# A layer's attention tail rewritten with four score banks and woven into the first expert groups, with unread products on TensorE

## The diff under test

Half 15 is taken out of the common loop on TensorE, VectorE and GpSimd. Its three parts use score banks 2 and 3, then 0 and 1, then 2 and 3, and so its first two score products are issued one behind the other. The output projection of batch 7 goes head pair by head pair, and waits for each pair's gated output alone. The first two experts' eight groups are issued in the order of `FIRST`, and the steps of batch 7 (sum of squares, transpose, router; on VectorE the residual sum, layernorm and choice) stand between them. `keep_busy` makes products that no one reads: four of 256 columns in half 15, and 34 of 512 columns: 13 in the boundary to layer 1, 4, 1 and 1 in the tail of layer 1's last batch, 4, 1, 1 and 9 around the last router of layer 1 and ahead of its experts. Expert 1's weights are split (`high`, `low`) before the attention.

```diff
@@ -493,10 +495,18 @@
                     link_pool.end(LOOPED // 4)
                 if eng is nc.vector:
                     link.end(LOOPED // 4)
-            for n in (12, 13, 14, 15):
+            for n in (12, 13, 14):
                 half(n, U_p1[n], 0, n, n // 2, n % 2, n // 2 % 2, n)
 
         LINKS = 26
+
+        FIRST = ((0, 0), (0, 1), (0, 2), (1, 1), (1, 0), (0, 3), (1, 2), (1, 3))
+
+        def use(x, g):
+
+            if isinstance(x, int) and (x, g) in ((1, 1), (0, 3)):
+                return 2 - x
+            return 2 * x + g // 2
 
...
@@ -583,13 +593,14 @@
                 sp.dma_start(expert_rows[bass.ds(n * rows, rows), :].rearrange("(j p) w -> p j w", p=P),
                              FILL[:, :, :].bitcast(F32)).then_inc(s_fill, 16)
             run_halves(sp, half)
+            half(15, U_p1[15], 0, 15, 7, 1, 1, 15)
 
 
...
@@ -745,13 +756,19 @@
             unused = FILL[:, :, D + 1:D + 2].rearrange("p j o -> p (j o)")
             nc.gpsimd.iota(unused, [[P, ROWS // P // HALVES]], base=2 * TOKENS, channel_multiplier=1).then_inc(s_fill_row, 1)
             low(0, 0)
+            low(1, 1)
             run_halves(pool, half)
+            mask(45, 1, 0)
+            batch_deviations(1, 6, 0)
+            sum_squares(14, 0)
+            mask(46, 0, 1)
+            pool.wait_ge(s_fill, 16 * 15)
+            nc.gpsimd.tensor_tensor(unused, unused, STEP[:, :].to_broadcast([P, ROWS // P // HALVES]), ALU.add).then_inc(s_fill_row, 1)
+            mask(47, 1, 2)
             sum_squares(15, 1)
             root_mean_squares(16, U_p1[16], 0, 1)
             batch_deviations(1, 7, 1)
 
-
-            low(1, 1)
 
             pool.wait_ge(x_done, B)
             nc.gpsimd.memset(CT[:, :, :, :], 0.0).then_inc(s_ct0, 1)
...
@@ -1008,19 +1027,18 @@
                 projections(-1, U_p1[-1], 0, 0, names)
             decays(0, 0, 0, 0, 0, 16, 0)
             high(0, 0, 16)
+            high(1, 1, 16)
             run_halves(act, half)
-            mean_squares(16, U_p1[16], 0, 1)
-            modulate(0, 16, U_p1[16], 0, 7, 1)
-            router_exp(16, U_p1[16], 0, 1)
+            half(15, U_p1[15], 0, 15, 7, 1, 1, 15)
...
 
-            expert(0, 0, 16, 0)
+            for n, (x, g) in enumerate(FIRST):
+                gate_step(x, g, x == 0)
+                if n == 0:
+                    mean_squares(16, U_p1[16], 0, 1)
+                if n == 2:
+                    modulate(0, 16, U_p1[16], 0, 7, 1)
+                if n == 4:
+                    router_exp(16, U_p1[16], 0, 1)
+                if n == 5:
+                    high(2, 0, 32)
             act.wait_ge(s_wl_raw, 32)
             nc.scalar.activation(WLH[:, :, :], WLR[:, :, :], ACT.Copy).then_inc(s_wl_hi, 1)
             with act.Fori(0, E0 // 2 - 1) as i:
-                expert(2 * i + 1, 1, 16 * i + 32, 1)
                 expert(2 * i + 2, 0, 16 * i + 32, 1)
-            expert(E0 - 1, 1, 16 * (E0 // 2 + 1), E0 - 1)
+                expert(2 * i + 3, 1, 16 * i + 48, 1)
             expert(E0, 0, 0, E0)
             act_boundary(2)
...
@@ -1243,9 +1269,11 @@
...
+                    dve.wait_ge(filled[4], n + (base1[4] + 1))
+                else:
+                    dve.wait_ge(sq_done, 2 * n + 2)
                 for k in range(2):
+                    if last and k == 1:
+                        dve.wait_ge(sq_done, 2 * n + 1)
                     nc.vector.scalar_tensor_tensor(
                         OT[:, hh, 2 * k:2 * k + 2, :].rearrange("p m t -> p (m t)"),
                         TO[:, hh, 2 * k:2 * k + 2, :].rearrange("p m t -> p (m t)"), 1.0, bank[4 + k][:, :],
...
@@ -1378,34 +1412,33 @@
             nc.vector.scalar_tensor_tensor(gs, gs, 1.0, ga, ALU.subtract, ALU.mult).then_inc(s_gates, 1)
             dve.wait_ge(s_nout, 16)
             run_halves(dve, half)
+            batch_statistics(1, 6, 0)
+            weigh(15, 1, 0)
+            gate_outputs(14, 0)
+            batch_normed(1, 6, 0)
+            weigh(15, 1, 1, 0, base1[0])
+            weigh(15, 1, 2, 2, base1[2] + 46)
+            batch_low(15, U_p1[15], 0, 6, 0)
             gate_outputs(15, 1)
-            add_attention(16, U_p1[16], 0, 7, 1)
-
+            batch_route(15, U_p1[15], 0, 6, 0)
+            batch_choose(6, 0)
             nc.vector.memset(COMB[:, :, 0:1], 1.0)
-            batch_statistics(1, 7, 1)
-            batch_choose(6, 0)
-            batch_normed(1, 7, 1)
-            batch_low(16, U_p1[16], 0, 7, 1)
-            batch_route(16, U_p1[16], 0, 7, 1)
-            batch_choose(7, 1)
...
 
                 k = g % 2
-                dve.wait_ge(emptied[k], 2 * x + (base2[k] + g // 2 + 1))
-                dve.wait_ge(filled[2 + k], 2 * x + (base2[2 + k] + g // 2 + 1))
+                dve.wait_ge(emptied[k], use(x, g) + (base2[k] + 1))
+                dve.wait_ge(filled[2 + k], use(x, g) + (base2[2 + k] + 1))
                 if at_least or g >= 2:
 
-                    dve.wait_ge(filled[4 + k], 2 * x + (base2[4 + k] + g // 2))
+                    dve.wait_ge(filled[4 + k], use(x, g) + base2[4 + k])
                 nc.vector.tensor_tensor(HB[:, k, :], SIL[:, k, :], bank[2 + k][:, :], ALU.mult).then_inc(emptied[2 + k], 1)
 
-            def expert(x, at_least):
+            def expert(x):
                 for g in range(NG):
-                    hidden(x, g, at_least)
-                    if g == 0 and at_least == 0:
-                        continue
-                    if at_least == 0 or (at_least == 1 and g == 0):
-                        first_expert((g - 1) % NG)
-                    elif g:
-                        add_expert(x, g - 1, base2, at_least)
+                    hidden(x, g, 2)
+                    if g:
+                        add_expert(x, g - 1, base2, 2)
                     else:
-                        add_expert(x - 1, NG - 1, base2, at_least - 1)
-
-            expert(0, 0)
-            expert(1, 1)
+                        add_expert(x - 1, NG - 1, base2, 2)
+
+            hidden(0, 0, 0)
+            hidden(0, 1, 0)
+            add_attention(16, U_p1[16], 0, 7, 1)
+            batch_statistics(1, 7, 1)
+            hidden(0, 2, 0)
+            first_expert(0)
+            batch_normed(1, 7, 1)
+            hidden(1, 1, 1)
+            first_expert(1)
+            batch_low(16, U_p1[16], 0, 7, 1)
+            first_expert(2)
+            hidden(1, 0, 1)
+            dve.wait_ge(s_comb, B - 1)
+            add_expert(1, 1, base2, 1)
+            batch_route(16, U_p1[16], 0, 7, 1)
+            hidden(0, 3, 1)
+            add_expert(1, 0, base2, 1)
+            batch_choose(7, 1)
+            hidden(1, 2, 1)
+            first_expert(3)
+            hidden(1, 3, 1)
+            add_expert(1, 2, base2, 1)
+            dve.wait_ge(s_comb, B)
             with dve.Fori(0, (E0 - 2) // 2) as i:
-                expert(2 * i + 2, 2)
-                expert(2 * i + 3, 2)
-            expert(E0, 2)
+                expert(2 * i + 2)
+                expert(2 * i + 3)
+            expert(E0)
             add_expert(E0, NG - 1, base2, 1)
             boundary(2, lambda g: combine(g, g + 1, B + g + 1))
 
...
@@ -1659,6 +1709,13 @@
...
 
+            def keep_busy(U, k, n, rows=None):
+
+                pe.wait_ge(emptied[k], U.base[k])
+                rows = WLR[:, 0, :] if rows is None else rows
+                for _ in range(n):
+                    mm(bank[k][:, 0:rows.shape[1]], IDN[:, :], rows, True, True)
+
...
@@ -1677,6 +1734,8 @@
                 U = U_b[k]
                 for g in range(NG + 1):
                     if g < NG:
+                        if k == 2:
+                            keep_busy(U_p3[-1], 7, 2 if g else 7)
                         pe.wait_ge(s_xh, BEFORE[k] + g + 1)
                         b_ = open_bank(U, ("tr", g))
...
-                        a = mm(bank[k][:, D * t:D * t + D], OT[:, j // 4, j % 4, P * t:P * t + P], WOR[:, j, :],
-                               j == 0, j == HT0 - 1)
+                        if j % 2 == 0:
+                            pe.wait_ge(emptied[4 + j // 2 % 2], HALVES - 1 + j // 4 + base1[4 + j // 2 % 2])
+                        for t in range(TT):
+                            a = mm(bank[k][:, D * t:D * t + D], OT[:, j // 4, j % 4, P * t:P * t + P], WOR[:, j, :],
+                                   j == 0 and t == 0, j == HT0 - 1, skip_group_check=True)
+                else:
+                    for t in range(TT):
+                        for j in range(HT0):
+                            a = mm(bank[k][:, D * t:D * t + D], OT[:, j // 4, j % 4, P * t:P * t + P], WOR[:, j, :],
+                                   j == 0, j == HT0 - 1)
                 a.then_inc(filled[k], 1)
 
...
             run_halves(pe, half)
-            for k in range(2):
-                pe.wait_ge(emptied[4 + k], HALVES + base1[4 + k])
+            U = U_p1[15]
+            tr, rt = U.bank((15, "tr")), U.bank((15, "rt"))
+            pe.wait_ge(emptied[tr], U.before(15, tr))
```

(166 more changed lines are left out.)

## The computation

```python
# layer 0
h = layernorm(x) * (1 + ca) + sa
q, k, v = h @ Wq.T, h @ Wk.T, h @ Wv.T                 # 16 heads of 64
log_decay = -softplus(h @ Wd.T + bd)
k = k * sigmoid(h @ Wg.T)
out = gla_scan(q, k, v, log_decay)   # s = exp(g_t) s + k_t^T v_t ; o_t = q_t s
out = out * rsqrt(mean(out * out, -1) + eps) * norm_w
x = x + ga * ((out * sigmoid(h @ Wog.T)) @ Wo.T)
h = layernorm(x) * (1 + cb) + sb
scores = sigmoid(h @ gate_w.T)       # 16 experts, the 8 best of scores + bias
y = sum_e combine[e] * (silu(h @ w_gate[e]) * (h @ w_up[e])) @ w_down[e]
x = x + gb * (y + shared expert of the same form)
# layer 1: layernorm, linear attention with two softmaxes, layernorm,
# 8 experts of which 2 are taken for each token
```

## The kernel as it stood

| | |
|---|---|
| median of 3 runs | 743.13 us (742.58 to 744.88) |
| the profiled execution's own time | 745.06 us |
| its span in the profile | 743.1 us |
| mean granted clock of TensorE | 0.943 |
| busy: PE, PEld, DVE, ACT, POOL | 648.8, 552.9, 474.8, 357.4, 257.8 us |
| attention of layer 0 ends, experts begin | about 299 to 338 us |
| layer 0's experts end, boundary to layer 1 | about 493 to 510 us |
| layer 1's last router and scatter of rows | about 606 to 647 us |

### Profiler output for the unedited kernel

How to read it: one execution, slowest core, us unless ns; L and a number is a source line. 1 busy time by engine, 2 the same in 40 slices (tenths; PEclk the granted TensorE clock), 3 DMA queues, 4 the chain that set the end, 5 groups by cost and what they waited for, 6 DMA issues and landing times.

```text
span 743.1 us, 14875 instructions
## 1 busy us (share of the span) xinstructions
PE 648.8 (87%) x4697; PEld 552.9 (74%) x4697; DVE 474.8 (64%) x1385; ACT 357.4 (48%) x880; POOL 257.8 (35%) x391
## 2 busy tenths in 40 slices
PE   5789999999999999767999999966999984399990
PEld 4667877777777777557888888854898874299990
DVE  6554465565656565536777777786787873357764
ACT  4666575647574656414222222217666561065650
POOL 4222343423342424224000000045147665445650
PEclk9999999999999999888999999996999997599995
DMA  9155443333343533110000000003232400212225
GB/s 321 52 182 127 104 104 91 104 90 104 89 110 82 138 86 92 34 56 11 22 21 21 21 21 21 21 0 107 72 93 74 127 18 25 58 46 71 70 58 180
DMA packets 44746, 58.08 MB, mean 78 GB/s; under 512 B 3465, under 2 KB 38569, under 8 KB 42393
## 3 DMA queue, kind: packets, MB, share of 16 engines
q1 hardware_dynamic: 42424, 52.78, 25.3%
q0 software_dynamic: 2272, 4.69, 1.9%
HBM read 37.79 MB, written 15.47 MB: 72 GB/s over the span
## 4 chain that ended last, share of the span: by engine, by line
PE 64%; DVE 12%; ACT 8%; POOL 6%; issue 6%; DMA 3%; ACTq 0%; DVEq 0%; SPq 0%; POOLq 0%
PE bank L1654 62%; POOL expert_rows L816 4%; ACT DB L955 3%; DVE PB L1259 1%; ACT Q L926 1%; ACT SQ L966 1%; DVE XH L1153 1%; PE bank L1802 1%; DMA OT<-wmod 1%; DMA HTB<-HT 1%; DVE TMP L1278 1%; PE bank L2034 1%; ACT KT L1049 1%; POOL BRS L727 1%; DVE ST L1140 1%
## 5 line engine op out<-in xcount | busy, mean ns | idle before, releaser
L1259 DVE TENSOR_TENSOR PB<-bank,DB 128x512 f32<-128x512 f32 x96 | 61.9, 687 | 79.2 <-PE bank L1654 77.4
L1654 PE MATMUL bank<-HTB,WAH 128*128 128x256 f32 x512 | 103.6, 298 | 4.4 <-ACT Q L926 3.3
L1654 PEld LDWEIGHTS bank<-HTB,WAH 128*128 128x128 f32 x512 | 79.7, 191 | 21.4 <-issue 7.6
L955 ACT ACTIVATE DB<-NR,NC 128x256 f32<-128x256 f32 (+1 forms) x256 | 93.4, 446 | 0.2 <-DVE PB L1259 0.2
L1024 ACT ACTIVATE SIL<-bank 128x512 f32<-128x512 f32 x68 | 40.6, 599 | 109.4 <-PE bank L1654 109.4
L1654 PE MATMUL bank<-HT,FWH 128*128 128x512 f32 x272 | 92.3, 421 | 0.0
L1411 DVE SCALAR_TENSOR_TENSOR ACC<-bank,COMB,ACC 128x128 f32<-128x128 f32 x256 | 72.1, 344 | 12.8 <-PE bank L1654 11.1
L1654 PEld LDWEIGHTS bank<-FW,HB 128*128 128x128 f32 x544 | 72.1, 194 | 10.4 <-DVE HB L1423 4.0
L1654 PE MATMUL bank<-FW,HB 128*128 128x128 f32 x544 | 72.8, 277 | 3.8 <-DVE HB L1423 3.8
L1654 PE MATMUL bank<-HTB,WAL 128*128 128x256 f32 x256 | 72.5, 283 | 0.0
L690 POOL TENSOR_TENSOR FWL<-FW,FWH 128x256 fp32r<-128x256 f32 x17 | 12.5, 733 | 154.7 <-ACT FWH L920 154.7
(11 more groups left out here) (233 smaller groups left out, 1374.6 us busy)
## 6 DMA issues: line engine op xcount, KB each, us to landing
NR<-decay_scratch SPq DMA_DIRECT2D x16, 1024.0 KB, 6.1
expert_rows<-FILL SPq DMA_DIRECT2D x16, 585.0 KB, 8.7
WALL<-w_ffn SPq DMA_DIRECT2D x8, 514.0 KB, 3.7
HTB<-HT SPq DMA_DIRECT2D x16, 256.0 KB, 2.5
FW<-w_ffn SPq DMA_DIRECT2D x17, 192.0 KB, 2.4
XB<-expert_rows SPq DMA_DIRECT2D x39, 65.0 KB, 1.9
GB<-gate_scratch SPq DMA_DIRECT2D x2, 1024.0 KB, 5.1
YK<-result_rows SPq DMA_DIRECT2D x4, 512.0 KB, 5.0
```

The costliest lines, as they stand in the source:

```text
L955: a = nc.scalar.activation(DB[:, par, e, wide * x_:wide * x_ + wide], NR[:, hh, h, at:S], ACT.Exp, scale=-1.0, bias=NC[:, c, bass.ds(b, 1) ...
L1259: nc.vector.tensor_tensor(PB[:, par, e, :], bank[2 + e][:, :], DB[:, par, e, :], ALU.mult).then_inc(emptied[2 + e], 1)
L1654: return nc.tensor.matmul(out_, lhsT, rhs, start=start, stop=stop, **kw)
```

## Timing with the edit

Faster: a run takes 1.1% less time than it did.

| | before | after |
|---|---|---|
| median | 744.0 us (742.58 to 745.59) | 736.13 us (735.23 to 736.72) |
| ratio, 95% interval | | 0.9886 (0.9858 to 0.9914) |
| the profiled execution's own time | 745.06 us | 736.03 us |
| its span in the profile | 743.1 us | 734.0 us |
| mean granted clock of TensorE | 0.943 | 0.971 |

What follows compares the result with a forecast made beforehand. Where the change acts, nothing was taken to be bound by one engine's work; TensorE waits or runs at slow clock. From 743.1 us, less 14 and 1.5, came about 727.5; predicted 728 us, range 721 to 735.

Steps and rivals of the forecast that it cites:

- some 20 us of idle time and low clock to win between 300 and 340 us: TensorE, 300 to 340 us: 15.15 us idle, about 19.7 us of full-clock work; about 20 us is waiting or slow clock.
- the early scores and the earlier output projection help, with 2 us left idle in the last half: Attention's end: second scores no longer wait for first outputs; half 15's last mask, weighing and outputs leave TensorE some 2 us idle.
- the short unread products cost 1 us: Half 15 on TensorE: the short products that no one reads cost about 1 us where they are not hidden.
- VectorE, with batch 7's steps among the groups, would hold TensorE up 3 us: First two experts: VectorE, with batch 7's small steps among eight groups, should hold TensorE up 3 us.
- each microsecond won there moves the end: Behind the weave TensorE stays full for the other experts, so each microsecond won at 300 to 340 us moves the end.
- the 14 us that the forecast counted for this stretch: 300 to 340 us: about 14 us of the 20 us won, as not all come back.
- a group takes 2.3 us: Experts: a group of products and down takes TensorE about 2.3 us, from 56.75 groups in 130 us.
- the wide unread products win 1.5 us: Ahead of layer 1: wide unread products keep the clock up, winning 1.5 to 2 us in all; the sum uses 1.5.
- The way to a slower kernel, in which they put back 17 us: 34 wide products, about 34 us, and a congested VectorE put back 17 us on the path: 745 us; slower, chance 0.04.

## Looking back

### Why the prediction was right in its direction and wrong in its size

The forecast was 728 us, in a range of 721 to 735; the kernel took 736.13 us, against 744.0 us before.

- **That TensorE had some 20 us of idle time and low clock to win between 300 and 340 us: right.** All five waits that stood there, 15.1 us in all, went away.
- **That the early scores and the earlier output projection help, with 2 us left idle in the last half: right, and more than counted.** TensorE has no idle time from 300 to 320 us beyond 0.1 us, and expert 0 starts 9.75 us earlier. The output projection took 3.84 us instead of 5.44, at the full clock. With the scores issued one by one again, and nothing else changed, it started 2.5 to 2.7 us later. How the remaining 7 us or so divide between the order of the projection, VectorE's order and the clock was not taken apart by a run.
- **That the short unread products cost 1 us: too much.** The outputs behind them started at 306.74 us, and could not have started before 306.63 us, when VectorE had emptied their banks: 0.1 us.
- **That VectorE, with batch 7's steps among the groups, would hold TensorE up 3 us: near.** TensorE waited 1.6 us for a copy into the experts' sum, and in the kernel with both orders below mended 1.0 us more for a hidden product.
- **That each microsecond won there moves the end, since "TensorE stays full" behind the weave: this is the step that failed.** It looked at batch 7's data and at the engines' loads, and put the wait for the next expert's weights at nothing. Expert 2's weights go into the buffer of expert 0, whose last reader is group (0, 3). In the old order four groups of expert 1 came between that group and expert 2, 6.6 us passed from the load to expert 2's first product, and the low part of the weights was ready 1.8 us early. In the new order (0, 3) is the sixth of eight, and only two groups are left for DMA, ScalarE and GpSimd. On both engines something stood in the wrong place: ScalarE waited for the DMA ahead of two SiLUs, for which TensorE waited 2.7 us, and GpSimd made layer 1's weights first (3.42 us of work), for which TensorE waited 3.4 us. Experts 0 and 1 took 29.76 us, and 29.22 us before, and the experts behind them 1.4 us more than before. So the 14 us that the forecast counted for this stretch came to 7.8: the experts' last sums start at 485.29 us instead of 493.12.
- **That a group takes 2.3 us: right.** From one group to the next it is 2.3 us at the full clock. With both orders mended the eight groups and batch 7's steps took 22.4 us, and expert 2 started 17.0 us earlier than in the kernel before, where the forecast had 14.
- **That the wide unread products win 1.5 us: near in the profiles, not seen in the times.** Without them the time was 736.74 us, not to be told from 736.13, while the stretch behind the experts was 1.3 us longer in the profiles. The way to a slower kernel, in which they put back 17 us, did not come.

The main cause of the measured outcome, then: the attention's end won about 9.8 us, and the woven part and the experts behind it gave back 7.1 us that they could have kept, by the late weights of expert 2 and the low clock that followed (7.3 us in experts 0 and 1 and 1.4 us behind them, less 1.6 us of low clock that came ahead of the late weights). Moving GpSimd's low part of expert 2's weights ahead of layer 1's weights, and nothing else, took the kernel to 0.9785 of the kernel before, where the changed kernel is at 0.9886; the intervals do not touch. Moving ScalarE's copy of them behind the last two SiLUs as well took it to 0.9763, or 726.65 us, near the 0.980 that the forecast stands for (728 of 743.1 us).

GpSimd executed its instructions in the order written: the low part of expert 2's weights (FWL), whose input was ready at 338.45 us, started at 344.25, right behind that of layer 1's weights (WLL). The Trainium skill, in PSUM — Partial Sum Buffer, section Engine vs sequencer instructions, calls the queues of ScalarE, VectorE and GpSimd strictly first in, first out; by that rule the trace agrees, as the 5.8 us between the readiness of FWL's input and its start show.

### What to carry to other kernels

When work is reordered around a shared buffer, find the last reader of each buffer that is reloaded, and count the time from there to the first use of the new contents along every engine that prepares them. A slack of 1.8 us over four groups does not survive when only two groups remain. On each engine that takes part, look at what stands ahead of the urgent step in its order: a wait for a DMA ahead of work that is ready, or work that is not needed for a long time. A new wait is paid twice where TensorE's clock falls in it: the changed kernel waited 3.4 us for the weights, and the experts behind then took 1.4 us longer, since they started at a clock of 0.50.

### What the runs showed of the hardware that was not expected

- The same wait of TensorE, 1.6 us in the middle of the weave, for VectorE's copy into the experts' sum ACC, was followed by the low clock in three of the seven profiles that have it, and not in the other four. In the changed kernel the clock of 330 to 333 us was 0.52; with expert 2's low part made first, in the same place of the same order, it was 1.00:

```profile
330.00:333.00 3.00, 3.00 (x12) 2.61 (x11) 1.04 (x4) 1.47 (x2) 0.00 (x0) 0.52 0.00 0
```

```profile
330.00:333.00 3.00, 3.00 (x19) 2.62 (x18) 1.79 (x7) 1.29 (x2) 0.00 (x0) 1.00 0.00 0
```

  It costs about 1.6 us: from the down product behind that wait to the load of expert 2's weights it is 7.83 us in the changed kernel and 6.24 us in the kernel with both orders mended. What decides it was not settled. The Trainium skill, in TensorE: Matmul & The Clock Gate, section What's actually happening, calls the number of slow products at a kernel's start run-variable. The traces here show such a variation in the middle of a kernel: one wait gave both clocks.
- An unread product of 512 columns in float32 took about 0.9 us at the full clock (four in 3.70 us). In the tail of layer 1's last batch four of them start the product behind them 3.5 us later than it starts without them, and yet the scatter's index row, at the end of that chain, is only 0.3 us later. TensorE's next waits (0.9 and 2.4 us) are gone, and 16 short products (MS by QT) that take 3.43 us without the unread ones take 1.95.
